# A gate tile cut into parts between the norms' passes, logit jobs interleaved with gate tiles, and a refitted step table in a selective-scan and mixture-of-experts kernel

## The chip, the cores and the metric

The kernel runs on one core of a Trainium2 chip. The metric is the time of one execution on the device in microseconds (us), as the median of several runs. Engines are named TensorE (PE in the rows, PEld for its weight loads), VectorE (DVE), ScalarE (ACT), GpSimd (POOL) and SyncE (SP, which here only issues transfers).

## The reference, cut to what matters

```python
xn = layernorm(x)                                    # x: 4 x 256 x 512
u, gate = split(xn @ W_in.T, 2)                      # 1024 channels each
u = silu(causal_conv4(u) + conv_b)
dt, Bm, Cm = split(u @ Wx.T, [32, 48])               # each rmsnormed
delta = softplus(dt @ Wdt.T + dt_bias)
# for every step t of 256, channel d of 1024, state n of 16:
state = exp(delta_t * A) * state + (delta_t * u_t) * B_t
y_t = sum over n of state * C_t
s = ((y + u * D) * silu(gate)) @ W_out.T
selected = argmax(xn @ gate_w.T + gate_b)            # 8 experts, one per token
g = silu(xn @ expert_w[selected].T + expert_b[selected])
out = x + s * g
```

All of it is fp32.

## The kernel before

The 4 batches of 256 steps and 1024 channels are cut into 32 units (a batch and 128 channels), two of which make a pair, and each unit into four chunks of 4 states: 128 chunks `q` of 128 x 1024 elements. A chunk goes through all engines: ScalarE writes the four exponentials `dA` into PSUM (L638), VectorE or GpSimd forms the product of `w = delta*u` with B (L846 on VectorE from a PSUM copy of w, L526 on GpSimd from SBUF), VectorE scans (L857), GpSimd multiplies by C (L535), and TensorE sums over states by adding transposes in PSUM (`sum_states`, L1064). Six state buffers go round, so a product waits for the sum of the chunk six earlier, which used its buffer. `POOLED_UNITS` lists the units whose second chunk gets its product on GpSimd.

All other work is cut into tasks, and a table by hand, `AT`, says at which chunk step each task stands; the tuple `FIRST` orders the tasks of one step. Every engine walks the same plan and issues its own part of each task, in that order, so each engine's queue is fixed. What happens before the first scan is step -1 and is written out as a list in `timetable`. The tasks that the texts speak of:

- T / TA: four transposes of a normalised token tile on TensorE, and their copy to `xnt` on ScalarE (L712). There are 8 token tiles.
- U / UA / UC: input projection of a pair, its first convolution tap on ScalarE (L727), the other taps on VectorE (L891). SU: silu of it.
- X, XS, XM, XR, XP, XN: dt, B, C of a batch and their norm; XN (VectorE) ends it.
- D / DX / DE / DP / DW / DM: delta of a pair: matmul with `wdt`, softplus on ScalarE (L796, then the two passes L811 and L813) and GpSimd, w, and w's copy to PSUM. Each D waits for XN of its batch.
- G / GA: a gate tile: four matmuls of 128x512 into one PSUM bank, `mp<-wg,xnt`, each two records in the trace, and its copy to `gt` (L750). SG: silu of a batch's gate.
- LG: the router's logits, four matmuls of 128x8 for every token tile, `mp<-gw,xnt`, here in two halves of four tiles (16 matmuls, 32 records). CH: the choice of expert on VectorE (L909 to L916); RT, RO, RP, SC: routing and scattering of the tokens.
- XT, XA, E, EV: an expert tile; Y: y times gate; B, BA: its transposes; O, OM, OA: the output projection of batches 0 to 2, OP to OF that of the last batch.
- WU: warm-up matmuls of 128x256 whose results nobody reads, two between the passes of the first norm and five after the transposes T 4 and T 5.

PSUM: `dA0` and `dA1` (two banks each), `wp`, `yp` and the two job banks `mp0` and `mp1`, which the jobs of `PE_KINDS` take in turns (`banks`); the logits hold one of the two from LG 0 to CH.

Of the kernel before, what the change touches and what calls it, by code (L numbers as in the profile page):

```python
# [145 lines left out]
LAST = CHUNKS + SUM + 3


def tasks_of(kind):
# [1147 lines left out]
```

## Time and profile before

| | |
|---|---|
| median of 3 runs (lowest, highest) | 536.41 us (534.94, 537.33) |
| the profiled execution, its time | 537.34 us |
| its span | 535.10 us |
| busy: VectorE, TensorE, GpSimd, ScalarE | 486.9, 452.9, 429.5, 372.9 us |
| mean granted TensorE clock | 0.918 |
| first scan starts | 39.28 us |
| products on VectorE, on GpSimd | 101, 27 |

Busy time is summed over an engine's instructions. TensorE's clock is given as a share of 2.4 GHz; 0.5 is the low level, and a value between is a mean over a stretch. The bracket at a row's end tells how long the engine had idled before that instruction and what ended it.

### The profile page before, as it was taken

What the parts mean: (1) busy time and instruction counts of PE and PEld (TensorE: products, weight loads), DVE (VectorE), ACT (ScalarE), POOL (GpSimd) and SP (SyncE); (2) the same over time, 40 slices, a digit from 0 to 9 for tenths busy, and PEclk for the clock granted to TensorE, in tenths of its full rate; (3) what the DMA queues carried; (4) which work ended last, traced back from release to release, by engine and by line L of the source; (5) the groups of instructions that cost most, each with busy time, mean ns of one, the idle gap of its engine ahead of it and who ended that gap; (6) DMA issues with size and microseconds to landing.
All of it is one profiled execution on the core that took longest, in us unless ns stands there. A gap on an engine that the chain in (4) does not pass through costs nothing. (4 is left out here: it accounts for less than half of the span.)

```text
span 535.1 us, 7064 instructions
## 1 busy us (share of the span) xinstructions
PE 452.9 (85%) x2206; PEld 330.5 (62%) x2206; DVE 486.9 (91%) x469; ACT 372.9 (70%) x807; POOL 429.5 (80%) x224
## 2 busy tenths in 40 slices
PE   6998999799898999988896787989877585855996
PEld 5865667465556557555665674857656474754764
DVE  3779369999998999999999999999999999899994
ACT  1465357776889856677999966867879766976550
POOL 1027435999967946999978999999889999999993
PEclk9995799899999999999997898999997777778899
DMA  8629402556337893346107610011002603000011
GB/s 272 259 93 399 160 0 80 181 198 251 118 138 238 316 347 104 126 149 234 43 0 259 235 42 0 21 59 41 1 2 82 253 21 101 16 2 0 11 69 40
DMA packets 21477, 66.39 MB, mean 124 GB/s; under 512 B 2784, under 2 KB 3040, under 8 KB 19264
## 3 DMA queue, kind: packets, MB, share of 16 engines
q1 hardware_dynamic: 18336, 57.02, 29.9%
q0 software_dynamic: 2256, 8.13, 4.3%
q10 hardware_dynamic: 848, 0.79, 0.5%
q8 instruction: 18, 0.29, 0.2%
q14 instruction: 19, 0.16, 0.1%
HBM read 53.74 MB, written 12.19 MB: 123 GB/s over the span
## 5 line engine op out<-in xcount | busy, mean ns | idle before, releaser
L535 POOL TENSOR_TENSOR st<-st,cb 128x1024 f32<-128x1024 f32 x127 | 297.4, 2359 | 46.3 <-DVE st L857 32.8
L857 DVE TENSOR_TENSOR_SCAN st<-dA,st 128x1024 f32<-128x1024 f32 x128 | 290.0, 2278 | 4.0 <-ACT dA L638 3.9
L638 ACT ACTIVATE dA<-dl,ch 128x255 f32<-128x255 f32 x512 | 212.2, 465 | 57.4 <-DVE st L857 56.7
L1064 PE MATMUL yp<-cst,st 128*128 128x128 f32 x1024 | 142.4, 295 | 18.1 <-POOL st L535 17.9
L1064 PEld LDWEIGHTS yp<-cst,st 128*128 128x128 f32 x1024 | 129.1, 154 | 30.1 <-POOL st L535 23.2
L846 DVE TENSOR_TENSOR st<-wp,bb 128x1024 f32<-128x1024 f32 x100 | 120.0, 1201 | 7.9 <-PE yp L1064 6.0
L1061 PE MATMUL mp<-wg,xnt 128*128 128x512 f32 x128 | 66.9, 672 | 2.0 <-ACT gt L750 1.3
L526 POOL TENSOR_TENSOR st<-wsb,bb 128x1024 f32<-128x1024 f32 x27 | 63.7, 2359 | 0.6 <-DMA bb<-bc_by_state 0.6
L1061 PE MATMUL mp<-shared,yd 128*128 128x256 f32 (+1 forms) x224 | 61.5, 430 | 2.4 <-issue 2.4
L1061 PE MATMUL mp<-shared,xgt 128*128 128x512 f32 x120 | 54.6, 598 | 3.5 <-ACT xgt L755 0.8
L1061 PEld LDWEIGHTS mp<-shared,yd 128*128 128x128 f32 x224 | 44.3, 204 | 13.7 <-issue 7.8
L1061 PE MATMUL mp<-xnt,wu 128*128 128x256 f32 x224 | 50.5, 381 | 0.3 <-DVE yr L1036 0.3
L1061 PEld LDWEIGHTS mp<-xnt,wu 128*128 128x128 f32 x224 | 42.0, 190 | 8.2 <-issue 1.9
L1061 PEld LDWEIGHTS mp<-wg,xnt 128*128 128x128 f32 x128 | 26.6, 218 | 32.5 <-issue 29.1
L891 DVE SCALAR_TENSOR_TENSOR ur<-mp,ch,ur 128x255 f32<-128x255 f32 (+2 forms) x84 | 33.9, 474 | 4.7 <-ACT ur L727 4.7
L1061 PEld LDWEIGHTS mp<-shared,xgt 128*128 128x128 f32 x120 | 21.6, 190 | 26.7 <-issue 22.9
L1064 PE MATMUL yp<-cst,ud 128*128 128x128 f32 x64 | 14.6, 315 | 26.3 <-DVE ygt L1031 26.3
L1064 PEld LDWEIGHTS yp<-cst,ud 128*128 128x128 f32 x64 | 8.2, 156 | 36.1 <-issue 35.6
L548 POOL TENSOR_TENSOR rstd<-mv,half 128x1 f32<-128x1 f32 x8 | 5.3, 668 | 30.5 <-DVE mv L874 30.5
L679 ACT ACT_TABLE_LOAD x21 | 26.9, 1283 | 0.4
L727 ACT ACTIVATE ur<-mp,ch 128x256 f32<-128x256 f32 x28 | 14.2, 558 | 16.8 <-PE mp L1061 16.8
L750 ACT ACTIVATE gt<-mp 128x512 f32<-128x512 f32 x16 | 9.4, 588 | 22.1 <-PE mp L1061 22.0
(126 smaller groups left out, 410.3 us busy)
## 6 DMA issues: line engine op xcount, KB each, us to landing
shared<-in_exp_w SPq DMA_DIRECT2D x15, 1024.0 KB, 5.1
bb<-bc_by_state SPq DMA_DIRECT2D x16, 512.0 KB, 5.0
cb<-bc_by_state SPq DMA_DIRECT2D x16, 512.0 KB, 6.4
tokens_by_expert<-xr POOLq DMA_DIRECT2D x1, 3840.0 KB, 15.3
fg<-tokens_by_expert SPq DMA_DIRECT2D x15, 256.0 KB, 5.9
ebr<-in_exp_b SPq DMA_DIRECT2D x15, 256.0 KB, 6.1
expert_rows<-yr SPq DMA_DIRECT2D x15, 256.0 KB, 2.1
shared<-in_x SPq DMA_DIRECT2D x8, 256.0 KB, 8.4
```

The costliest lines, as they stand in the source:

```text
L526: nc.gpsimd.tensor_tensor(state(q), wsb[:, (i % 2) * STEPS:(i % 2 + 1) * STEPS].unsqueeze(1).broadcast_to([P, NC, STEPS]), bb[:, c * CW:(c ...
L535: nc.gpsimd.tensor_tensor(st[:, q % R_STATE, :], st[:, q % R_STATE, :], cb[:, c * CW:(c + 1) * CW], ALU.mult).then_inc(cm_done, 1)
L548: nc.gpsimd.tensor_tensor(rstd[:, t[1]:t[1] + 1], mv[:, t[1], 1:2], half[:, 0:1], ALU.pow).then_inc(rstd_done, 1)
L638: last = nc.scalar.activation(dA[q % 2][:, n * STEPS + 1:(n + 1) * STEPS], dl[:, i % R_DELTA, 1:STEPS], ACT.Exp, scale=ch[:, j, at:at + 1])
L679: nc.scalar.preload_act_table_set(name)
L727: last = nc.scalar.activation(ur[:, (2 * p + h) % R_U, :], m[:, h * STEPS:(h + 1) * STEPS], ACT.Identity, scale=ch[:, j, TAPS - 1:TAPS], b ...
L750: nc.scalar.activation(gt[:, b % 2, tt, col:col + GW], m[:, 0:GW], ACT.Copy).then_inc(freed["G"], 1)
L846: nc.vector.tensor_tensor(state(q), w[:, (i % 2) * STEPS:(i % 2 + 1) * STEPS].unsqueeze(1).broadcast_to([P, NC, STEPS]), rows.rearrange("p ...
L857: nc.vector.tensor_tensor_scan(st[:, q % R_STATE, :], dA[q % 2][:, :], st[:, q % R_STATE, :], 0.0, ALU.mult, ALU.add).then_inc(scan_done, 1)
L891: ins = nc.vector.scalar_tensor_tensor(out=o[:, k:STEPS], in0=m[:, h * STEPS:(h + 1) * STEPS - k], scalar=ch[:, j, TAPS - 1 - k:TAPS - k], ...
L1061: return nc.tensor.matmul(o, l, r, start=start, stop=stop, skip_group_check=True)
L1064: return nc.tensor.matmul(o, src, ident, is_transpose=True, start=start, stop=stop, skip_group_check=True)
```

## The change

1. The warm-ups WU are gone. Gate tile (0, 0) is computed in four parts, one per contraction tile, in their places: one between X 0 and XM 0, three after T 5, into the bank `yp`. Its eviction GA stands after the first half of the softplus and ahead of the exponentials of chunk 0.
2. Logits are eight jobs, one per token tile. At step 0 jobs 0 to 3 alternate with the four parts of gate tile (0, 1), also in `yp`; at step 1 jobs 4 to 7 stand with the parts of (0, 2) in an `mp` bank. T 6 goes ahead of the first logit job; T 7 comes after the fourth pair, its copy TA 7 at step 1. The first sum of states, which writes `yp`, waits for the first two gate evictions.
3. Units 1, 15 and 27 leave `POOLED_UNITS`: 24 products on GpSimd.
4. Nearly all rows of `AT`, `FIRST` and `B_LOAD_AT` are refitted; of the table two lines are shown.

```diff
-POOLED_UNITS = (1, 3, 4, 5, 6, 7, 8, 10, 11, 12, 13, 14, 15, 16, 17, 18, 19, 20, 21, 22, 23, 24, 26, 27, 29, 30, 31)
-B_LOAD_AT = ((28, 27, 30, 31), (25, 28, 28, 26), (26, 31, 30, 28))
+POOLED_UNITS = (3, 4, 5, 6, 7, 8, 10, 11, 12, 13, 14, 16, 17, 18, 19, 20, 21, 22, 23, 24, 26, 29, 30, 31)
+B_LOAD_AT = ((28, 27, 28, 30), (25, 26, 26, 27), (28, 25, 27, 29))
...
-    "D": (2, 8, 14, 24, 30, 40, 47, 58, 62, 70, 77, 90, 95, 102, 110),
+    "D": (3, 8, 14, 26, 30, 39, 47, 55, 62, 70, 77, 89, 93, 102, 109),
...
-    "O": (59, 64, 74, 74, 85, 87, 93, 100, 107, 114, 119, 121),
+    "O": (62, 64, 72, 74, 85, 87, 93, 98, 107, 114, 118, 121),
...
-              ("LN", 4), ("LN", 5), ("LF", 4), ("LF", 5), ("X", 0), ("WU", 0), ("XS", 0), ("XM", 0), ("XR", 0),
-              ("T", 4), ("T", 5), ("WU", 1),
+              ("LN", 4), ("LN", 5), ("LF", 4), ("LF", 5), ("X", 0), ("G", 0, 0), ("XS", 0), ("XM", 0), ("XR", 0),
+              ("T", 4), ("T", 5), ("GP", 0, 0, 1), ("GP", 0, 0, 2), ("GP", 0, 0, 3),
               ("XP", 0), ("TA", 4), ("TA", 5), ("XN", 0), ("LN", 6), ("LN", 7), ("LF", 6), ("CL", 0),
-              ("D", 0), ("BB", 0), ("DX", 0), ("DP", 0), ("DW", 0), ("DM", 0)]
+              ("D", 0), ("BB", 0), ("DX", 0), ("GA", 0, 0), ("DP", 0), ("DW", 0), ("DM", 0)]
+    at[0] = [("T", 6), ("TA", 6), ("LG", 0), ("G", 0, 1), ("LG", 1), ("GP", 0, 1, 1), ("LG", 2), ("GP", 0, 1, 2),
+             ("LG", 3), ("GP", 0, 1, 3), ("T", 7)]
+    at[1] = [("TA", 7), ("GA", 0, 1), ("LG", 4), ("LG", 5), ("G", 0, 2), ("LG", 6), ("GP", 0, 2, 1), ("LG", 7), ("GP", 0, 2, 2),
+             ("GP", 0, 2, 3)]
+    at[2] = [("GA", 0, 2)]
...
                     if i:
                         pe.wait_ge(y_taken, i)
+                    else:
+                        pe.wait_ge(freed["G"], 2)
...
+            def gate_piece(m, b, g, k):
+
+                tt, col = divmod(g * GW, CHAN)
+                at = (TB * b + tt) * P
+                return mm(m[:, 0:GW], xnt[:, k, at:at + P], wg[:, k, col:col + GW], k == 0, k == KT - 1)
...
+                    if t[0] == "GP":
+                        _, b, g, k = t
+                        last = gate_piece(bank(("G", b, g)), b, g, k)
+                        if k == KT - 1:
+                            last.then_inc(filled["G"], 1)
                         continue
...
                         pe.wait_ge(freed["T"], TB * (b + 1))
+                        if n == 1:
+                            pe.wait_ge(freed["G"], 1)
+                        if (b, g) in SPLIT_GATES:
+                            gate_piece(m, b, g, 0)
+                            continue
```

TensorE's queue at steps 0 to 3, before. `mp<-gw,xnt` are logits, `mp<-cst,shared` the transposes T 6 and T 7, `mp<-wg,xnt` gate tiles, `mp<-nt,wdt` is D 1, and the `yp` rows are the first sums of states.

```order
L1061 MATMUL mp<-gw,xnt 128x8 x16
L1064 MATMUL mp<-cst,shared 128x128 x8
L1061 MATMUL mp<-wg,xnt 128x512 x4
L1061 MATMUL mp<-gw,xnt 128x8 x16
L1061 MATMUL mp<-wg,xnt 128x512 x4
L1061 MATMUL mp<-nt,wdt 128x256 x2
L1064 MATMUL yp<-cst,ud 128x128 x2
L1064 MATMUL yp<-cst,st 128x128 x16
```

The same place now, from the fourth logit job on (T 6 and three pairs of a logit job and a gate part stand ahead):

```order
L1064 MATMUL mp<-gw,xnt 128x8 x4
L1064 MATMUL yp<-wg,xnt 128x512
L1067 MATMUL mp<-cst,shared 128x128 x4
L1064 MATMUL mp<-gw,xnt 128x8 x8
L1064 MATMUL mp<-wg,xnt 128x512
L1064 MATMUL mp<-gw,xnt 128x8 x4
L1064 MATMUL mp<-wg,xnt 128x512
L1064 MATMUL mp<-gw,xnt 128x8 x4
L1064 MATMUL mp<-wg,xnt 128x512 x2
L1067 MATMUL yp<-cst,ud 128x128 x2
L1067 MATMUL yp<-cst,st 128x128 x16
L1064 MATMUL mp<-nt,wdt 128x256 x2
```

Single gate parts stand between the logit jobs, one whole gate tile less stands ahead of the first sum, and D 1 has moved behind the sums.

ScalarE's queue from the exponentials of chunks 2 and 3 on, before (L638 exponentials, L750 gate evictions, L796 softplus inputs, L727 first tap, L811 and L813 softplus passes):

```order
L638 ACTIVATE dA<-dl,ch 128x255 x8
L750 ACTIVATE gt<-mp 128x512
L638 ACTIVATE dA<-dl,ch 128x255 x4
L648 ACTIVATE ud<-ur,ch 128x256
L750 ACTIVATE gt<-mp 128x512
L796 ACTIVATE spx<-mp,ch 128x256 x2
L796 ACTIVATE dl<-mp,ch 128x256 x2
L638 ACTIVATE dA<-dl,ch 128x255 x4
L750 ACTIVATE gt<-mp 128x512
L638 ACTIVATE dA<-dl,ch 128x255 x4
L727 ACTIVATE ur<-mp,ch 128x256 x2
L811 ACTIVATE spx<-spx 128x512
```

and now, from the copy of T 7 on, behind the exponentials of chunk 2 (line numbers are three higher):

```order
L715 ACTIVATE xnt<-mp 128x4x128
L753 ACTIVATE gt<-yp 128x512
L641 ACTIVATE dA<-dl,ch 128x255 x4
L753 ACTIVATE gt<-mp 128x512
L641 ACTIVATE dA<-dl,ch 128x255 x4
L651 ACTIVATE ud<-ur,ch 128x256
L799 ACTIVATE spx<-mp,ch 128x256 x2
L799 ACTIVATE dl<-mp,ch 128x256 x2
L641 ACTIVATE dA<-dl,ch 128x255 x4
L814 ACTIVATE spx<-spx 128x512
L816 ACTIVATE spx<-spx 128x512
L641 ACTIVATE dA<-dl,ch 128x255 x4
```

The eviction of gate tile (0, 2) now stands ahead of the exponentials of chunk 4 (before, that of tile (0, 0) did), and the softplus passes ahead of those of chunk 6.

## Rows read from the trace of the kernel before

**Rows 1.** Busy time by stretch: us, then each engine's busy us, clock, DMA share.

```profile
39.28:60.00 20.72, 19.35 (x68) 12.96 (x69) 16.75 (x17) 10.13 (x24) 14.51 (x8) 0.58 0.91 349
...
60.00:80.00 20.00, 20.00 (x83) 12.64 (x82) 11.06 (x13) 10.54 (x24) 7.25 (x4) 0.95 0.09 26
```

**Rows 2.** VectorE's timeline of the opening: start us, us, instruction, idle before it.

```profile
56.91 0.23 DVE L909 TENSOR_TENSOR mp<-mp,rw 128x64 f32<-128x64 f32 x1 [3.40 <-PE mp L1061]
...
58.44 2.28 DVE L857 TENSOR_TENSOR_SCAN st<-dA,st 128x1024 f32<-128x1024 f32 x1
...
65.49 1.23 DVE L846 TENSOR_TENSOR st<-wp,bb 128x1024 f32<-128x1024 f32 x1 [4.77 <-PE yp L1064]
...
74.29 2.43 DVE L891 SCALAR_TENSOR_TENSOR ur<-mp,ch,ur 128x255 f32<-128x255 f32 x6 [3.58 <-ACT ur L727]
...
76.63 2.28 DVE L857 TENSOR_TENSOR_SCAN st<-dA,st 128x1024 f32<-128x1024 f32 x1
...
88.39 2.43 DVE L891 SCALAR_TENSOR_TENSOR ur<-mp,ch,ur 128x255 f32<-128x255 f32 x6 [0.44 <-ACT ur L727]
```

**Rows 3.** TensorE by stretch: us, busy, granted clock, DMA share, GB/s.

```profile
28.00:33.90 5.90, 5.70 (x28) 1.00 0.00 1
...
36.90:42.50 5.60, 5.60 (x33) 0.62 0.97 323
...
46.10:52.50 6.40, 6.38 (x8) 0.54 1.03 414
...
52.50:56.60 4.10, 4.10 (x33) 0.85 1.02 389
```

**Rows 4.** TensorE's timeline of the opening.

```profile
31.38 2.32 PE L1061 MATMUL yp<-cst 128*128 128x256 f32 x10
...
36.91 5.78 PE L1061 MATMUL mp<-gw,xnt 128*128 128x8 f32 x32
...
46.12 6.57 PE L1061 MATMUL mp<-wg,xnt 128*128 128x512 f32 x8 [0.69 <-ACT xnt L712]
...
52.52 4.25 PE L1061 MATMUL mp<-gw,xnt 128*128 128x8 f32 x32
...
62.98 1.13 PE L1061 MATMUL mp<-nt,wdt 32*128 32x256 f32 x4
...
66.06 3.60 PE L1061 MATMUL mp<-wg,xnt 128*128 128x512 f32 x8
...
69.50 3.62 PE L1061 MATMUL mp<-xnt,wu 128*128 128x256 f32 x16
...
72.95 1.04 PE L1064 MATMUL yp<-cst,st 128*128 128x128 f32 x8
```

**Rows 5.** ScalarE's timeline of the opening, then a group of the page.

```profile
37.47 1.67 ACT L638 ACTIVATE dA<-dl,ch 128x255 f32<-128x255 f32 x4 [0.49 <-POOL dl L556]
...
64.15 0.84 ACT L796 ACTIVATE spx<-mp,ch 128x256 f32<-128x256 f32 x2 [0.46 <-PE mp L1061]
...
65.59 1.68 ACT L638 ACTIVATE dA<-dl,ch 128x255 f32<-128x255 f32 x4
...
73.16 1.02 ACT L727 ACTIVATE ur<-mp,ch 128x256 f32<-128x256 f32 x2 [1.31 <-PE mp L1061]
...
74.07 0.62 ACT L811 ACTIVATE spx<-spx 128x512 f32<-128x512 f32 x1
...
L750 ACT ACTIVATE gt<-mp 128x512 f32<-128x512 f32 x16 | 9.4, 588 | 22.1 <-PE mp L1061 22.0
```

**Rows 6.** Groups by line: the products on VectorE and on GpSimd; busy us, mean ns.

```profile
L846 DVE TENSOR_TENSOR st<-wp,bb 128x1024 f32<-128x1024 f32 x100 | 120.0, 1201 | 7.9 <-PE yp L1064 6.0
...
L526 POOL TENSOR_TENSOR st<-wsb,bb 128x1024 f32<-128x1024 f32 x27 | 63.7, 2359 | 0.6 <-DMA bb<-bc_by_state 0.6
```

**Rows 7.** VectorE's timeline late in batches 1 and 3.

```profile
298.05 0.42 DVE L1031 TENSOR_TENSOR ygt<-yp,gt 128x256 f32<-128x256 f32 x1 [1.33 <-PE yp L1064]
...
463.29 2.29 DVE L857 TENSOR_TENSOR_SCAN st<-dA,st 128x1024 f32<-128x1024 f32 x1 [1.50 <-ACT dA L638]
```

More of the change, by code:

```diff
@@ L120 @@
     "RP": (6,),
[6 rows of a table removed]
[6 rows of a table added]
     "SF": (60, 85, 107),
[4 rows of a table removed]
[4 rows of a table added]
     "OR": (124,),
[8 rows of a table removed]
-}
-FIRST = ("FG", "LG", "T", "XM", "UA", "UC", "XR", "E", "XP", "TA", "DE", "XN", "DP", "O", "X", "G", "D", "OQ",
-         "XT", "SU", "RO", "OL", "BE", "EV", "GA", "OF", "OM", "XS", "BA", "BL", "B", "U", "DM", "RP", "DW", "OR",
-         "SC", "OP", "CH", "DX", "RT", "Y", "LN", "XA", "OA")
[5 rows of a table added]
+}
+FIRST = ("UA", "OQ", "FG", "OA", "OP", "XP", "XR", "XM", "XN", "E", "RO", "O", "DP", "BE", "OM", "UC", "D", "SU",
+         "EV", "OF", "X", "CH", "G", "DE", "GA", "OL", "BL", "DW", "BA", "XT", "SC", "B", "U", "DM", "RT", "OR",
+         "Y", "DX", "XA", "XS", "RP")
 LAST = CHUNKS + SUM + 3
+SPLIT_GATES = ((0, 0), (0, 1), (0, 2))
 def tasks_of(kind):
@@ L157, in tasks_of @@
         return [(kind, p) for p in late]
-    if kind in ("T", "TA"):
-        return [(kind, t) for t in range(TT - 2, TT)]
     if kind in ("X", "XS", "XM", "XR", "XP", "XN"):
@@ L164, in tasks_of @@
     if kind in ("G", "GA"):
-        return [(kind,) + t for t in tiles]
+        return [(kind,) + t for t in tiles if t not in SPLIT_GATES]
     if kind in ("O", "OM"):
@@ L197, in timetable @@
             put(q, *task)
-    for q in range(LAST + 1):
+    for q in range(3, LAST + 1):
         at[q].sort(key=lambda t: FIRST.index("SU" if t[0] in ("SG", "SF") else t[0]))
@@ L209 @@
 JOBS = [t for t in ORDER if t[0] in PE_KINDS]
-SPARE_BANKS = {("U", 2): "yp", ("U", 3): "wp", ("T", 2): "dA0 low", ("T", 3): "dA0 high", ("T", 5): "dA1 low"}
+SPARE_BANKS = {("U", 2): "yp", ("U", 3): "wp", ("T", 2): "dA0 low", ("T", 3): "dA0 high", ("T", 5): "dA1 low",
+               ("G", 0, 0): "yp", ("G", 0, 1): "yp"}
 WARM = (3, 1)
-WARM_BY_NORMS = (2, 5)
 def banks(jobs):
@@ L223, in banks @@
         b = 1 - last
-        if ("LG", 0) in bank and ("LG", 1) not in bank:
+        if ("LG", 0) in bank and ("LG", TT - 1) not in bank:
             b = 1 - bank[("LG", 0)]
@@ L227, in banks @@
             b = 1 - bank[("OP", 0)]
-        if t == ("LG", 1):
+        if t[0] == "LG" and t[1]:
             b = bank[("LG", 0)]
-        bank[t], before[t] = b, had[b] if t != ("LG", 1) else None
+        bank[t], before[t] = b, had[b] if t[0] != "LG" or t[1] == 0 else None
         had[b], last = t, b
@@ L915, in choose @@
                 link(nc.vector.tensor_reduce(s8[:, 1, :], score, AX.X, ALU.min))
-                nc.vector.tensor_tensor(v(oneh), score, by_tile(s8[:, 1, :]), ALU.is_equal).then_inc(freed["LG"], 2)
+                nc.vector.tensor_tensor(v(oneh), score, by_tile(s8[:, 1, :]), ALU.is_equal).then_inc(freed["LG"], TT)
             def route(m):
@@ L1014, in _ @@
                         dve.wait_ge(l_rw, 16)
-                        dve.wait_ge(filled["LG"], 2)
+                        dve.wait_ge(filled["LG"], TT)
                         choose(bank(("LG", 0)))
@@ L1105, in _ @@
                         continue
-                    if t[0] == "WU":
-                        pe.wait_ge(freed["U"], 3)
-                        warm(WARM_BY_NORMS[t[1]])
+                    if t[0] == "GP":
[3 more added lines that the diff above has]
+                            last.then_inc(filled["G"], 1)
                         continue
@@ L1167, in _ @@
                             pe.wait_ge(l_wg, 16)
-                        tt, col = divmod(g * GW, CHAN)
-                        at = (TB * b + tt) * P
+                            pe.wait_ge(freed["U"], 3)
                         pe.wait_ge(freed["T"], TB * (b + 1))
+                        if n == 1:
[3 more added lines that the diff above has]
+                            continue
                         for k in range(KT):
-                            last = mm(m[:, 0:GW], xnt[:, k, at:at + P], wg[:, k, col:col + GW], k == 0, k == KT - 1)
+                            last = gate_piece(m, b, g, k)
                     if t[0] == "LG":
@@ L1175, in _ @@
                             pe.wait_ge(l_gw, 16)
-                        for tt in range(n * TT // 2, (n + 1) * TT // 2):
-                            pe.wait_ge(freed["T"], tt + 1)
-                            for k in range(KT):
-                                last = mm(bank(("LG", 0))[:, tt * EXPERTS:(tt + 1) * EXPERTS], xnt[:, k, tt * P:(tt + 1) * P],
-                                          gw[:, k, :], k == 0, k == KT - 1)
+                        pe.wait_ge(freed["T"], n + 1)
+                        for k in range(KT):
+                            last = mm(m[:, n * EXPERTS:(n + 1) * EXPERTS], xnt[:, k, n * P:(n + 1) * P],
+                                      gw[:, k, :], k == 0, k == KT - 1)
                     if t[0] == "RT":
-                        pe.wait_ge(freed["LG"], 2)
+                        pe.wait_ge(freed["LG"], TT)
                         mm(m[:, 0:NE], cst[:, C_TRI:C_TRI + P], oneh[:, :], True, True)
```

73 rows, old and new, of the table AT are left out of this document.

## The prediction

> **What bounds the kernel now.** I read the stretches by stage first, then the engines' timelines of the opening, then the groups by line. After the opening VectorE sets the pace: each of the 128 chunks needs a scan and most need a product (VectorE 1.20 us, GpSimd 2.36 us for the same product) [rows 6]. The exception is the stretch from the first scan to about 77 us. The reader is to see there VectorE busy for 16.75 of 20.72 us and then for only 11.06 of 20, while TensorE is busy throughout [rows 1]. VectorE's timeline says what it waits for: 3.40 us before CH for the last logit job, 4.77 us before product 6 for the first sum of states on TensorE, 3.58 us before the first late convolution, which stands behind TensorE and ScalarE work [rows 2]. TensorE is slow there because of its clock: it granted 1.00 up to 33.9 us, 0.62 while the first 32 logit records ran, 0.54 under the first gate tile and 0.85 under the second 32 logit records [rows 3]; 1.00 is 2.4 GHz and the low level 1.2 GHz. So a logit half cost 5.78 and 4.25 us and a gate tile 6.57 us, against 3.60 us for the same tile at the full clock [rows 4].
>
> **The prologue (ends with scan 0).** Gate piece one takes the place of two warm-up matmuls, pieces two to four of five. Five warm-ups took 2.32 us, so two are 0.93; a piece at the full clock is 3.60 / 4 = 0.90 [rows 4]. The first swap costs nothing, the second 2.70 - 2.32 = 0.38 us at most, just ahead of D 0, which also waits for VectorE's norm. The gate weights are there: no transfer was under way from 28.0 us on (DMA share 0.00 [rows 3]). On ScalarE the tile's eviction, 0.59 us, now stands ahead of the first exponentials, which had idled 0.49 us for GpSimd [rows 5]: 0.1 us that lies beside the same delay. Between 0 and +0.4 I take the middle, **+0.2 us**.
>
> **The opening.** Logit jobs now stand alone, eight of four matmuls, alternating with gate pieces, and one whole gate tile has left for the prologue. The prices come from both sides. At the full clock a logit job is at most 4.25 / 4 = 1.06 us and a piece 0.90; at the half clock a logit job is 5.78 / 4 = 1.45 and a piece 6.57 / 4 = 1.64 [rows 4]. What no row shows is the clock that the alternation gets. The rows on pure logits show that TensorE, busy without a gap (5.60 of 5.60 us), loses the full clock all the same: 0.62 over 5.60 us is 1.3 us at the full level, 0.85 over 4.10 us is 2.9 us [rows 3]. The alternation is half gate pieces, nearer to the mixed stretch before 33.9 us that kept 1.00. I therefore take the full clock for the first four pairs, and let it fall 2.1 us after logit jobs 4 and 5 begin, which stand together with a transpose ahead of them (between the 1.3 and the 2.9).
>
> The walk, from 36.91 us [rows 4]: transpose 6 at 0.52 (half of the eight-flip sum, 1.04), four pairs at 1.96, transpose 7 at 0.52, two logit jobs at 1.06: 47.9 us. Then at the half clock two logit jobs and four pieces, 9.46 us: the gate tile ends at 57.4 and the last logit job 2 x 1.64 earlier, at 54.1.
> - VectorE is through scan 3 at 53.5 (56.91 less the idle of 3.40 [rows 2]) and has product 5 (now its own) until 54.7, so CH waits for nothing; it took 1.53 us [rows 2], to 56.2.
> - ScalarE's queue now has that gate tile's eviction **ahead of** the exponentials of chunk 4: 57.4 + 0.59 + 1.67 [rows 5] = 59.7. This is the added wait: behind it stand exponentials 4, and so scan 4, later than its 58.44. Scan 4 ends at 61.9, and product 6 follows at once; it had waited until 65.49.
> - TensorE: ten flips at half (0.26 each, twice the full price) end the first sum at 60.0, eight more at 61.6, D 1 (1.13) at 62.7. ScalarE: softplus inputs take 1.44 us after that (64.15 to 65.59, where the exponentials began [rows 5]), exponentials 5 run to 65.8, scan 5 to 68.0 and product 7 to 69.2 (2.28 and 1.20 us); the two softplus passes of 0.62 and exponentials 6 end at 68.7, the evictions for the convolution (1.02) at 69.8; U 4 at 3.6 after D 1 is in time.
> - The convolution runs 69.8 to 72.2, so scan 6 starts at 72.2 against 76.63: **-4.4 us**. From there VectorE idled only 0.44 us up to the next convolution at 88.39 [rows 2], so the shift is kept.
>
> The bounds by the same walk: at the full clock throughout, logits end at 51.8 and the tile at 53.6, CH ends at 56.2, D 1 at 57.1, the convolution begins at 64.1 and scan 6 at 66.5: -10.1. At half from 38.2 us on (where it fell before), logits end at 59.7, the tile at 62.9, scan 4 starts at 65.2, D 1 ends at 67.7 if the clock is back by the second sum, scan 6 starts at 77.2: +0.6.
>
> **Three products move to VectorE** (chunks 5, 61 and 109). Each costs it 1.20 us and frees 2.36 us of GpSimd [rows 6]. Chunk 5 is in the walk. Chunk 109 falls just ahead of scan 109, which idled 1.50 us for ScalarE's exponentials behind a long silu with two table loads; chunk 61 is shortly before the idle of 1.33 us at 298.05 [rows 7]. Both fit into that idle: **0**, and +2.4 if those idles are gone for other reasons; GpSimd's freed time is given no price, since VectorE is as full.
>
> **The rest of the table**: some 90 steps move by one to five chunks. Output job O 0,0,0, which stood on TensorE ahead of the sums that the 298.05 row waits for, goes from 59 to 62, past them. D 8 goes from 58 to 55, ahead of XN 2 (56) on which it waits; behind it on TensorE stand sums that nobody on VectorE needs for two chunks. The last output tile is issued one chunk earlier, at 125. On SP's queue three loads of the next batch's B rows come up to six chunks earlier, each waiting for a product; behind them there stand stores and residual loads with slack. The nearest rows for a gain or a loss are the two idles, 1.33 and 1.50 [rows 7]: -2.8 to +2.8. I take half of the first as gained, **-0.7**, since one such cause is visibly removed.
>
> **The sum**: +0.2 - 4.4 + 0 - 0.7 = -4.9 us. The profiled execution took 537.34 us (span 535.10), 0.93 above the median of 536.41. Against its own time that is 532.4; against the median, which the new median will be compared with, **531.5 us**.
>
> **A rule against the trace.** The rows show the clock falling under logit records although TensorE idled nowhere [rows 3]. The Trainium skill (TensorE: Matmul & The Clock Gate, section What's actually happening) has it the other way: the engine is throttled when idle, and activity releases it. By that rule the alternation, which has no gap, would keep the full clock and the time would be the first rival's. The trace does not agree with it for matmuls of 8 columns; whether it does for the mix no row shows.
>
> **The rivals.**
> 1. The clock holds through the alternation. For it: 1.00 in the mixed prologue. Against it: logit jobs 4 and 5 in a row. 536.4 + 0.2 - 10.1 - 0.7 = **525.8 us**.
> 2. The clock falls at the first logit job as before, since the jobs ahead of it are the same, and comes back once the tile is done: 536.4 + 0.2 + 0.6 - 0.7 = **536.5 us**, no change.
> 3. Slower: it falls there and, with only two pieces side by side instead of a whole tile (0.54 over 6.40 us [rows 3] means that only the last 0.5 us of a tile had the full clock back), stays low through the sums and U 4. Then both sums take 4.7 us, D 1 2.3, U 4 7.2: D 1 ends at 69.9, U 4 at 77.1, the convolution starts at 78.1, scan 6 at 80.5, +3.9: 536.4 + 0.2 + 3.9 - 0.7 = **539.8 us**. It decides from the point where the low clock outlasts 67 us.
> 4. The change does what it says, but the two late products and the moved steps find no idle: -4.4 + 0.2 + 2.4 + 1.0, **535.6 us**.
>
> **How the numbers follow.** About 0.5%, 2.7 us, is what a measurement of this kernel can tell from no change. Chances: the forecast 0.47 (its own range 529 to 534.5; 0.42 of it faster, 0.05 within 0.5%), rival 1 0.17 (all faster), rival 2 0.17 (0.01 faster, 0.13 same, 0.03 slower), rival 3 0.11 (0.02 same, 0.09 slower), rival 4 0.08 (0.07 same, 0.01 slower). That is 0.60 faster, 0.27 same, 0.13 slower. The range goes from 526.0, which takes in most of rival 1 with a small gain of the table less, to 538.0, which takes in rival 2 with its spread and leaves rival 3 out.
>
> **What would show it.** Right: granted clock near 1.00 from 37 to about 48 us, then lower until about 60; no idle on VectorE before CH; product 6 right behind scan 4; scan 6 at 71 to 74 us; VectorE's busy time up by about 3.6 us and GpSimd's down by 7.1. Each of these can fail by itself. Wrong: scan 6 before 69 us (rival 1) or after 76 (rivals 2 and 3), or scan 6 early and the end not, which would put the loss into the table (rival 4).

## The result, and the profile after

| | before | after |
|---|---|---|
| median (lowest, highest) | 536.48 us (534.94, 537.33), 4 runs | 529.67 us (528.03, 531.28), 4 runs |
| the profiled execution, its span | 537.34, 535.10 us | 531.28, 529.5 us |
| busy: VectorE, TensorE, GpSimd, ScalarE | 486.9, 452.9, 429.5, 372.9 us | 490.3, 443.4, 423.0, 375.3 us |
| first scan, scan 6 | 39.28, 76.63 us | 39.38, 67.93 us |

The changed kernel is faster: ratio 0.9876, 95% interval 0.9838 to 0.9914, or 6.8 us between the medians. In a second set of runs it took 529.19 us (7 runs) against 535.18: 0.990 (0.9866 to 0.9935). Line numbers of the changed kernel are three higher. Times are of executions in the faster of two states; of one kernel below, the tile not in the prologue, four of twelve executions were in the slower one (547.83 to 551.01 us, mean granted clock 0.90 to 0.91, the others 0.925 to 0.939) and are left out of its figures.

TensorE after, by stretch (length and busy time in us, records, granted clock, DMA share, GB/s); it answers to [rows 3]:

```profile
28.00:33.90 5.90, 5.90 (x22) 1.00 0.00 1
36.90:45.80 8.90, 8.90 (x58) 1.00 1.02 356
45.80:47.90 2.10, 2.10 (x15) 1.00 1.03 417
47.90:53.60 5.70, 5.70 (x19) 0.56 1.02 405
57.00:63.10 6.10, 6.10 (x35) 1.00 0.41 151
```

The rows show that four pairs of logit job and gate piece ran at 1.00, where before the clock was 0.62 from 36.9 us on, and that it fell nevertheless, after 47.9 us, while TensorE was busy for 5.70 of 5.70 us. TensorE's timeline after (start, length) gives the prices and the moment [rows 4]:

```profile
37.62 0.96 PE L1064 MATMUL mp<-gw,xnt 128*128 128x8 f32 x8
38.43 1.10 PE L1064 MATMUL yp<-wg,xnt 128*128 128x512 f32 x2
...
45.06 1.85 PE L1064 MATMUL mp<-gw,xnt 128*128 128x8 f32 x16
...
48.52 1.98 PE L1064 MATMUL mp<-wg,xnt 128*128 128x512 f32 x2
...
51.86 3.73 PE L1064 MATMUL mp<-wg,xnt 128*128 128x512 f32 x4
...
55.65 1.91 PE L1067 MATMUL yp<-cst,st 128*128 128x128 f32 x16
57.49 1.13 PE L1064 MATMUL mp<-nt,wdt 32*128 32x256 f32 x4
58.55 3.72 PE L1064 MATMUL mp<-xnt,wu 128*128 128x256 f32 x16
```

A pair takes 1.75 us (38.43 to 40.18 is the next gate piece). The clock falls during the piece that begins at 48.52, and is back when the sums begin at 55.41: 16 transposes' records in 1.91 us is the full-clock price (before, 8 took 1.04).

The two queues shown ahead of the prediction both hold two gate tiles between T 6 and the first sum, so it is not there that a tile is gone. The one that left for the prologue is the third, 3.60 us at 66.06 [rows 4], which stood between the first sums and U 4; now U 4 follows D 1 at once. Over the whole stretch from 36.9 to 62.3 us the granted clock went from 0.60 to 0.87 (before, then after):

```profile
36.90:62.30 25.40, 24.03 (x88) 0.60 0.87 323
36.90:62.30 25.40, 25.40 (x130) 0.87 0.89 335
```

U 4 ends at 62.27 us instead of 73.12, 10.9 us earlier. The tile is 3.6 of that; the clock, by these two shares of 25.4 us, is an estimated 6.9.

VectorE's timeline after, with the idle ahead in brackets [rows 2]:

```profile
57.81 2.29 DVE L860 TENSOR_TENSOR_SCAN st<-dA,st 128x1024 f32<-128x1024 f32 x1 [1.57 <-ACT dA L641]
60.02 1.20 DVE L849 TENSOR_TENSOR st<-wp,bb 128x1024 f32<-128x1024 f32 x1
61.80 2.29 DVE L860 TENSOR_TENSOR_SCAN st<-dA,st 128x1024 f32<-128x1024 f32 x1 [0.58 <-ACT dA L641]
...
65.59 2.43 DVE L894 SCALAR_TENSOR_TENSOR ur<-mp,ch,ur 128x255 f32<-128x255 f32 x6 [0.38 <-ACT ur L730]
67.93 2.28 DVE L860 TENSOR_TENSOR_SCAN st<-dA,st 128x1024 f32<-128x1024 f32 x1
...
74.75 0.42 DVE L1034 TENSOR_TENSOR ygt<-yp,gt 128x256 f32<-128x256 f32 x1 [1.25 <-ACT gt L777]
```

The idles before CH (3.40 us) and before product 6 (4.77) are gone, that of the convolution is 0.38 instead of 3.58. Two new waits stand there: scan 4 for the exponentials that the eviction of gate tile (0, 2) delays, and Y 0 for the silu of the gate (L777). ScalarE's rows for these two:

```profile
55.63 0.60 ACT L753 ACTIVATE gt<-mp 128x512 f32<-128x512 f32 x1 [6.94 <-PE mp L1064]
56.12 1.66 ACT L641 ACTIVATE dA<-dl,ch 128x255 f32<-128x255 f32 x4
...
72.70 1.91 ACT L777 ACTIVATE gt<-gt 128x2048 f32<-128x2048 f32 x1
```

The products, from the groups by line [rows 6]:

```profile
L849 DVE TENSOR_TENSOR st<-wp,bb 128x1024 f32<-128x1024 f32 x103 | 123.5, 1200 | 2.5 <-PE yp L1067 0.9 <-DMA bb<-bc_by_state 0.8 <-issue 0.5
L529 POOL TENSOR_TENSOR st<-wsb,bb 128x1024 f32<-128x1024 f32 x24 | 56.7, 2363 | 0.0
```

And the scan of chunk 109, which had idled 1.50 us [rows 7], now that its product runs on VectorE ahead of it:

```profile
457.92 2.29 DVE L860 TENSOR_TENSOR_SCAN st<-dA,st 128x1024 f32<-128x1024 f32 x1 [0.36 <-ACT dA L641]
```

Since VectorE runs its 128 scans in the same order in every version, the start of scan q, less its start before, shows at which chunk time is won or lost. A task that moved from behind scan q to ahead of it counts there as lost, too. The table is worked out from the scans' rows of each trace (us; the last column is the span). The experiments below refer to it.

| kernel | scan 0 | 6 | 15 | 30 | 60 | 63 | 127 | span |
|---|---|---|---|---|---|---|---|---|
| after | +0.1 | -8.7 | -6.3 | -5.7 | -4.5 | -6.3 | -5.4 | -5.6 |
| after, second profile | +0.2 | -11.4 | -9.2 | -8.5 | -7.0 | -8.7 | -9.6 | -9.9 |
| 27 products | 0.0 | -8.8 | -6.8 | -6.1 | -7.0 | -7.4 | -6.9 | -7.2 |
| no alternation | +0.4 | -8.4 | -6.0 | -6.1 | -3.1 | -4.9 | -4.1 | -4.3 |
| old opening | +0.4 | -1.1 | +1.1 | +1.0 | +3.3 | +1.6 | +1.0 | +0.7 |
| old table | +0.4 | -11.2 | -10.9 | -10.9 | -10.9 | -11.2 | -11.1 | -11.1 |
| old table, 24 products | +0.7 | -10.8 | -10.6 | -10.6 | -9.6 | -11.0 | -10.9 | -10.9 |
| old table, all alternating | +0.8 | -10.8 | -10.5 | -10.5 | -9.8 | -10.1 | -10.0 | -10.0 |
| old table, no alternation | -0.1 | -10.0 | -10.2 | -10.2 | -10.4 | -10.7 | -8.9 | -8.9 |
| old table, tile not in prologue | +0.5 | -4.0 | -4.1 | -4.1 | -4.1 | -3.0 | -1.1 | -1.1 |
| old order, new steps | 0.0 | -8.8 | -8.4 | -8.5 | -6.4 | -8.1 | -7.4 | -3.4 |
| old rows early | 0.0 | -8.8 | -9.0 | -9.0 | -7.2 | -8.9 | -9.6 | -9.9 |
| old rows late | +1.2 | -10.4 | -8.1 | -8.2 | -5.6 | -7.0 | -6.9 | -6.8 |

So in the profile after, the opening won 8.7 us, twice the forecast, and 3.1 us of it were lost again, most by scan 30. Of the 3.0 us up to scan 30, 0.4 are a Y (0.42 us) that moved from step 30 to 29 and so ahead of that scan; VectorE's idle time between scans 6 and 30 grew by 2.4 us, from 5.9 to 8.3.

### The profile page after: what moved, and what is told of

The parts are those of the page before. It is cut to its first block and busy times, and to the rows that moved or that the text cites. A ratio compares the mean times of both kernels' runs of the same rounds, so it can differ in the third digit from the quotient of the medians.

```text
span 529.5 us, 7039 instructions
## 1 busy us (share of the span) xinstructions
PE 443.4 (84%) x2192; PEld 323.5 (61%) x2192; DVE 490.3 (93%) x472; ACT 375.3 (71%) x809; POOL 423.0 (80%) x221
## 5 line engine op out<-in xcount | busy, mean ns | idle before, releaser
L641 ACT ACTIVATE dA<-dl,ch 128x255 f32<-128x255 f32 x512 | 212.5, 465 | 53.7 <-DVE st L860 53.6
L1067 PE MATMUL yp<-cst,st 128*128 128x128 f32 x1024 | 139.8, 293 | 19.1 <-POOL st L538 18.8
L1067 PEld LDWEIGHTS yp<-cst,st 128*128 128x128 f32 x1024 | 127.7, 153 | 30.0 <-POOL st L538 24.2
L849 DVE TENSOR_TENSOR st<-wp,bb 128x1024 f32<-128x1024 f32 x103 | 123.5, 1200 | 2.5 <-PE yp L1067 0.9
L1064 PE MATMUL mp<-wg,xnt 128*128 128x512 f32 x112 | 58.3, 666 | 3.4 <-ACT yd L764 2.5
L529 POOL TENSOR_TENSOR st<-wsb,bb 128x1024 f32<-128x1024 f32 x24 | 56.7, 2363 | 0.0
L1064 PEld LDWEIGHTS mp<-wg,xnt 128*128 128x128 f32 x112 | 22.6, 214 | 27.6 <-issue 23.0
L567 POOL TENSOR_TENSOR dl<-dl,spx 128x512 f32<-128x512 f32 x15 | 19.1, 1275 | 7.2 <-ACT spx L816 7.2
```

Of the source, the lines that this page charges most:

```text
L529: nc.gpsimd.tensor_tensor(state(q), wsb[:, (i % 2) * STEPS:(i % 2 + 1) * STEPS].unsqueeze(1).broadcast_to([P, NC, STEPS]), bb[:, c * CW:(c ...
L567: nc.gpsimd.tensor_tensor(d, d, spx[:, :], ALU.add).then_inc(delta_done, 1)
L641: last = nc.scalar.activation(dA[q % 2][:, n * STEPS + 1:(n + 1) * STEPS], dl[:, i % R_DELTA, 1:STEPS], ACT.Exp, scale=ch[:, j, at:at + 1])
L849: nc.vector.tensor_tensor(state(q), w[:, (i % 2) * STEPS:(i % 2 + 1) * STEPS].unsqueeze(1).broadcast_to([P, NC, STEPS]), rows.rearrange("p ...
L1064: return nc.tensor.matmul(o, l, r, start=start, stop=stop, skip_group_check=True)
L1067: return nc.tensor.matmul(o, src, ident, is_transpose=True, start=start, stop=stop, skip_group_check=True)
```

## The experiments

**27 products: are the three products free?** The changed kernel with before's list.

```diff
-POOLED_UNITS = (3, 4, 5, 6, 7, 8, 10, 11, 12, 13, 14, 16, ...
+POOLED_UNITS = (1, 3, 4, 5, 6, 7, 8, 10, 11, 12, 13, 14, 15, 16, ...
```

> The changed kernel with the three products (chunks 5, 61, 109) back on GpSimd, all else as changed. Theory (they fell into VectorE's idle time): no change, 529.7 us within 1 us; the idle before the scan of chunk 109 and near chunk 62 is back (0.4 to 1.5 us each) and VectorE's busy time is 3.6 us less. Rival 1 (VectorE is the bound and pays each): 2.4 us faster, 527.3 us. Rival 2 (GpSimd's freed 7 us is what counts): slower, 531.5 us or more.

Measured: 529.78 us (527.12 to 530.69), ratio 0.9884 (0.9842 to 0.9926): the same time. With product 5 back on GpSimd, VectorE simply waits longer at the same place, and the idle of batch 1 near chunk 61 is there as before (VectorE's timeline):

```profile
57.71 2.29 DVE L860 TENSOR_TENSOR_SCAN st<-dA,st 128x1024 f32<-128x1024 f32 x1 [2.69 <-ACT dA L641]
...
290.69 0.42 DVE L1034 TENSOR_TENSOR ygt<-yp,gt 128x256 f32<-128x256 f32 x1 [1.24 <-PE mp L1067]
```

2.69 is 1.12 more than the 1.57 after, about the product's 1.20. The products move into idle time, as forecast; the idle of 1.50 us ahead of scan 109 is back as well, and VectorE is busy for 3.5 us less. One thing doesn't fit: in the shift table this profile is 1.5 us ahead of the changed kernel's at scan 127, 0.7 of it won between scans 30 and 63 and 0.4 behind. The medians don't show that, and one pair of profiles whose clocks differ in the late stretches can't settle it. The second row says more: O 0,0,0 stands three steps later here as well, and yet an idle of nearly the same size stands where [rows 7] had 1.33 us, now for transposes on TensorE; after, product 61 fills it.

**No alternation: what does the interleaving give?** The changed kernel with four logit jobs in a row, then the tile, twice.

```diff
-("LG", 0), ("G", 0, 1), ("LG", 1), ("GP", 0, 1, 1), ("LG", 2), ("GP", 0, 1, 2), ("LG", 3), ("GP", 0, 1, 3)
+("LG", 0), ("LG", 1), ("LG", 2), ("LG", 3), ("G", 0, 1), ("GP", 0, 1, 1), ("GP", 0, 1, 2), ("GP", 0, 1, 3)
```

> The changed kernel with the same jobs at the same steps, but logit jobs 0 to 3 in a row and then the four parts of gate tile (0,1), and jobs 4 to 7 in a row and then the parts of (0,2). Theory (the alternation keeps TensorE's clock): the granted clock falls near 38 to 39 us, gate tile (0,2) ends near 60 us instead of 55.5, scan 6 starts near 73 us instead of 67.9, and the time is 3 to 6 us longer, 533 to 536 us. Rival (the gain is the tile that left for the prologue, and the order inside a step does not matter): 529.7 us within 1 us.

Measured: 532.23 us (529.62 to 534.79, 12 runs), ratio 0.994 (0.9908 to 0.9971), so 2.6 us slower than the changed kernel by the medians, with intervals that just overlap (0.9908 here, 0.9914 there). TensorE's windows:

```profile
36.90:45.80 8.90, 8.90 (x43) 0.68 0.99 352
45.80:53.60 7.80, 7.80 (x45) 0.93 1.02 411
36.90:62.30 25.40, 25.40 (x129) 0.87 0.88 328
```

The clock falls in the first half, as before, and is back for the second half, although four logit jobs stand in a row there, too; the changed kernel's profile has it the other way round, 1.00 and then 0.56. That is why scan 6 is at -8.4 here against -8.7, and not 5 us later as the theory had it: in this pair of profiles both pay for one low stretch, and only its place differs. From 36.9 to 62.3 us both have 0.87. Most of what the opening gives back of the clock (0.60 before) is thus there without the alternation; which other part of the new opening brings it, no run shows. Nor do these profiles place the 2.6 us: of the difference, 0.3 us stand at scan 6, nothing at scan 30, and 1.3 at the end.

**Old opening: does the table alone give anything?** Before's steps -1 to 2, with the refitted rows, order and products from step 3 on.

```diff
-        at[q].sort(key=lambda t: FIRST.index(...))
+        at[q].sort(key=lambda t: (FIRST if q < 3 else LATER).index(...))
```

> The kernel before with its own opening (steps -1 to 2, warm-ups, logits in two halves, chunk 5 on GpSimd) and the changed table, order and products from step 3 on. Theory (the opening carries the whole gain and the table is worth nothing by itself): scan 6 near 76.6 us and 536.5 us within 1.5 us. Rival 1 (the table costs the 3 us that were lost between scan 6 and the end): 539 to 540 us. Rival 2 (the table gains by itself): 534 us or less.

Measured: 536.99 us (532.1 to 539.93, 12 runs), ratio 1.0036 (1.0002 to 1.0069). The time is the theory's: the table by itself gains nothing and, by the ratio, costs about 2 us (0.1 to 3.7). In the shift table it goes from -1.1 at scan 6 to +1.1 at scan 15.

**Old table: the new opening alone.** The new lists for steps -1 to 2, D 1 at step 3 and chunk 5 on VectorE, with the products of chunks 61 and 109 on GpSimd and before's `AT`, `FIRST` and `B_LOAD_AT` for all else.

```diff
-    "D": (3, 8, 14, 26, 30, 39, 47, 55, 62, ...
+    "D": (3, 8, 14, 24, 30, 40, 47, 58, 62, ...
-FIRST = ("UA", "OQ", "FG", "OA", "OP", ...
+FIRST = ("FG", "LG", "T", "XM", "UA", ...
```

> The changed kernel's opening (steps -1 to 2, and D 1 at step 3; chunk 5 on VectorE) with the table, order and the products of chunks 61 and 109 of the kernel before. Theory (the opening carries the whole gain): 529.7 us within 1.5 us, scan 6 near 68 us. Rival 1 (the new table loses 3 us): 526.7 us. Rival 2 (the old table, made for the old opening, gives part of the gain back): 531.5 us or more.

Measured: **525.89 us** (525.55 to 527.84), ratio 0.9834 (0.9795 to 0.9873), below both kernels and near rival 1's time. Its TensorE window and VectorE's rows:

```profile
36.90:62.30 25.40, 24.35 (x141) 1.00 0.90 337
```

```profile
65.49 2.28 DVE L858 TENSOR_TENSOR_SCAN st<-dA,st 128x1024 f32<-128x1024 f32 x1
...
73.34 0.42 DVE L1032 TENSOR_TENSOR ygt<-yp,gt 128x256 f32<-128x256 f32 x1
```

The clock held throughout the opening, scan 6 stands at -11.2, and the shift is still -11.1 at the end: the old table keeps all that the opening wins. Y 0 waits for nothing, because the whole of RP stands ahead of it. This kernel differs from the changed one in three things: the table, the two late products and, in these profiles, the clock; the last four runs take them apart.

**Old table, all alternating.** Logit job 5 goes behind the first part of tile (0, 2), so that no two logit jobs stand side by side.

```diff
-("LG", 4), ("LG", 5), ("G", 0, 2), ("LG", 6), ("GP", 0, 2, 1), ("LG", 7), ("GP", 0, 2, 2), ("GP", 0, 2, 3)
+("LG", 4), ("G", 0, 2), ("LG", 5), ("GP", 0, 2, 1), ("LG", 6), ("GP", 0, 2, 2), ("LG", 7), ("GP", 0, 2, 3)
```

> The new opening with the old table (525.9 us), but logit job 5 moved behind the first part of gate tile (0,2), so that no two logit jobs stand side by side. Theory (where two logit jobs stand together the clock is at risk; in some executions it falls there): 0 to 2 us faster and a narrower spread. Rival (the clock already held with the old table, the pair is harmless): 525.9 us within 1 us.

Measured: 527.01 us (526.17 to 528.14), ratio 0.9848 (0.982 to 0.9876). No gain over 525.89, so the theory failed; with the clock at 1.00 in both profiles there was nothing left to win.

**Old table, tile not in the prologue.** The warm-ups are back, the three tiles are computed one place later, tile (0, 2) whole at step 3.

```diff
-("X", 0), ("G", 0, 0), ("XS", 0) ... ("T", 5), ("GP", 0, 0, 1), ("GP", 0, 0, 2), ("GP", 0, 0, 3),
+("X", 0), ("WU", 0), ("XS", 0) ... ("T", 5), ("WU", 1),
-    "G": (4, 5, 9, ...
+    "G": (3, 4, 5, 9, ...
```

> The new opening with the old table, but the seven warm-up matmuls back in the prologue and the gate tiles one later: tile (0,0) alternates with logits 0 to 3, (0,1) with 4 to 7, and (0,2) stands whole at step 3 ahead of D 1. Theory (part of the gain is one tile's time less on TensorE ahead of D 1): D 1 about 3.6 us later, scan 6 2 to 3.5 us later, 528 to 529.5 us. Rival (the alternation alone makes the gain): 525.9 us within 1 us.

Measured: 533.5 us (532.25 to 536.78, 8 runs), ratio 0.9965 (0.9937 to 0.9993), 0.0131 above the old-table kernel's, some 7 us; the profiled execution took 535.81 us. More than expected, and the trace says why: the tile ahead of D 1 costs its 3.6 us, and then its eviction, which this table puts at step 4 behind the softplus and the exponentials, keeps the `mp` bank from U 4. TensorE, and the convolution on VectorE behind it:

```profile
54.33 3.60 PE L1063 MATMUL mp<-wg,xnt 128*128 128x512 f32 x8
57.86 1.12 PE L1063 MATMUL mp<-nt,wdt 32*128 32x256 f32 x4
63.88 5.24 PE L1063 MATMUL mp<-xnt,wu 128*128 128x256 f32 x16 [4.90 <-ACT gt L752]
```

```profile
70.29 2.43 DVE L893 SCALAR_TENSOR_TENSOR ur<-mp,ch,ur 128x255 f32<-128x255 f32 x6 [4.72 <-ACT ur L729]
```

D 1 comes 3.4 us later than with the tile in the prologue (54.48 there), U 4 7.2 us later (56.66 there), and after 4.90 us without work it runs at a clock of 0.70 (5.24 us instead of 3.72). So the run confounds two things: about 3.4 of the 7.2 us at scan 6 are the tile, the rest is the place that I gave its eviction. It isn't the old place of that tile either: before, it stood behind D 1 and the first sums [rows 4].

**Old table, no alternation.** The lists of the second experiment on the old table.

> The new opening with the old table, with logit jobs 0 to 3 and 4 to 7 in a row ahead of gate tiles (0,1) and (0,2). Theory (alternation keeps the clock): the clock falls near 39 us and is back some 10 us later, the tiles end 3 us later, and the time is 2 to 4 us longer, 528 to 530 us. Rival (only the place of the tile matters): 525.9 us within 1 us.

Measured: 530.69 us (527.3 to 533.26, 10 runs), ratio 0.9926 (0.9894 to 0.9957), 4.8 us above the old-table kernel and 3.7 above the all-alternating one, which ran on the same chip and whose interval (up to 0.9876) lies below this one. So the alternation is worth time under the old table. The clock falls early again, to 0.81 in 36.9 to 45.8 us. Over the longer stretch it is 0.93, against 1.00 in the old-table kernel. TensorE's window and timeline:

```profile
36.90:62.30 25.40, 25.00 (x137) 0.93 0.89 332
```

```profile
37.45 3.64 PE L1062 MATMUL mp<-gw,xnt 128*128 128x8 f32 x32
40.94 5.38 PE L1062 MATMUL yp<-wg,xnt 128*128 128x512 f32 x8
...
46.59 3.64 PE L1062 MATMUL mp<-gw,xnt 128*128 128x8 f32 x32
50.09 3.68 PE L1062 MATMUL mp<-wg,xnt 128*128 128x512 f32 x8
```

The first row of logit jobs costs the same 3.64 us as the second; it is the tile behind it that pays (5.38 against 3.68). Twice out of two, then, the clock falls in the first row of logit jobs or in the tile behind it; in neither kernel does it fall in the second row. In ten profiles out of ten the alternation keeps it at 1.00 up to 45.8 us. The profile, of an execution at 527.96 us and so near the fastest, is 1.1 us behind the old-table kernel at scan 6, and loses 1.8 more behind scan 63. Where the slower executions lose the rest isn't shown.

**Old order, new steps.** The changed kernel with before's `FIRST` (the order of tasks in one step).

> The changed kernel with the old order of tasks inside a step and all step numbers as changed. Theory (the loss of the new table against the old one, 3.8 us, comes from the step numbers): 529.7 us within 1 us. Rival (it comes from the order inside a step, as Y 0 ahead of RP, where VectorE waits 1.25 us for the silu): 526 to 528 us.

Measured: 532.02 us (527.4 to 534.12, 11 runs), ratio 0.992 (0.989 to 0.995), no gain as a whole. The shift table parts it in two. From scan 6 to scan 30 the kernel loses 0.4 us where the changed one loses 3.0 and 2.9 in its two profiles; Y 0 doesn't wait. At the end it loses 4.0 between scan 127 and the end of the span. On TensorE two transposes of a Y (`wp<-cst,ygt`) now stand ahead of the last output job and wait for VectorE, and the job behind them runs at a clock of 0.75. TensorE's rows, then after's, where the job runs first, then VectorE's here:

```profile
512.45 0.44 PE L1065 MATMUL wp<-cst,ygt 128*128 128x128 f32 x2 [2.44 <-DVE ygt L1032]
512.73 7.01 PE L1062 MATMUL mp<-shared,yd 128*128 128x512 f32 x12
...
519.79 3.66 PE L1065 MATMUL yp<-cst,st 128*128 128x128 f32 x32
```

```profile
511.95 5.32 PE L1064 MATMUL mp<-shared,yd 128*128 128x512 f32 x12
517.10 0.38 PE L1067 MATMUL wp<-cst,ygt 128*128 128x128 f32 x2
```

```profile
523.49 0.42 DVE L1032 TENSOR_TENSOR ygt<-yp,gt 128x256 f32<-128x256 f32 x1 [5.26 <-PE yp L1065]
```

After, that wait is 0.91 us. The 2.44 us and the 1.69 by which the job is longer make up the loss. By this profile the early loss is one of order, not of step numbers; at the end the new order is the better one. Neither the theory's time nor the rival's was met.

**The change again, and the table in two halves.** Four kernels side by side on one chip: the changed kernel; old rows and old order below step 34 with the refitted ones above; the complement; and the old-table kernel with 24 products.

> The changed kernel once more, to stand beside the next three on the same chip. Theory (the refitted table costs about 4 us against the old one under the new opening): about 529.7 us again, some 3 to 4 us above the third kernel of this set. Rival (the 3.8 us between them were the clock's luck in a handful of executions): 526 to 528, within 1 us of the third kernel.

> The changed kernel with the old table's step numbers and order for every task below step 34, the refitted ones from there on. In the changed kernel's trace the shift of the scans shrinks from -8.7 us at scan 6 to -5.7 at scan 30 and is -5.6 at the end, so the loss lies below step 34. Theory (the early rows carry the table's loss): 526 us, and the scans stay 10 to 11 us ahead of before from scan 6 to the end, if the clock holds until 53 us. Rival (it is spread, or it is the late rows): 528 to 530.

> The complement: refitted step numbers and order below step 34, the old ones from there on. Theory (early rows carry the loss): 529.5 us, as the changed kernel, with the idle of about 1.2 us ahead of Y 0 and the shrinking shift up to scan 30. Rival (late rows): 526.

> The new opening with the old table as in the earlier run of that kind, and all three products on VectorE (24 on GpSimd) instead of one. Theory (the late products cost VectorE 1.20 us each but lie beside idles that the old table still has, 1.00 us at scan 62 and 1.49 at scan 109): 526 us, within 0.7 us of that run's 525.9. Rival (they find no cover): 528.3, by 2.4 us more.

```diff
-        at[q].sort(key=lambda t: FIRST.index(...))
+        at[q].sort(key=lambda t: (FIRST if q < 34 else LATER).index(...))
```

| | median (lowest, highest) | ratio, interval |
|---|---|---|
| the change again | 529.19 us (527.01, 531.58) | 0.990 (0.9866 to 0.9935) |
| old rows early | 526.33 us (525.71, 528.32) | 0.9847 (0.981 to 0.9884) |
| old rows late | 530.74 us (527.93, 532.01) | 0.9912 (0.9886 to 0.9938) |
| old table, 24 products | 528.21 us (526.02, 531.0) | 0.9884 (0.9843 to 0.9924) |

The changed kernel's second profile is of its fastest execution, 527.01 us. Its windows, and VectorE's rows:

```profile
47.90:53.60 5.70, 5.70 (x37) 1.00 1.03 404
```

```profile
65.20 2.28 DVE L860 TENSOR_TENSOR_SCAN st<-dA,st 128x1024 f32<-128x1024 f32 x1
...
72.48 0.42 DVE L1034 TENSOR_TENSOR ygt<-yp,gt 128x256 f32<-128x256 f32 x1 [1.46 <-ACT gt L777]
...
99.20 2.29 DVE L860 TENSOR_TENSOR_SCAN st<-dA,st 128x1024 f32<-128x1024 f32 x1 [0.56 <-POOL st L529]
106.96 0.69 DVE L1039 TENSOR_TENSOR yr<-mp,ebr 128x512 f32<-128x512 f32 x1 [1.03 <-PE mp L1064]
```

The same program kept the full clock this time, and scan 6 came 2.7 us earlier than in the first profile (65.20 against 67.93). The early loss is the same: 2.9 us from scan 6 to scan 30, beginning with Y 0, which waits 1.46 us for the silu. By its median, 529.19 us, the kernel is back at the theory's time, but only 1.0 us above the old table with 24 products, where 3 to 4 were expected (2.9 above old rows early).

With old rows below step 34 the clock fell in the profile (0.57 from 47.9 to 53.6 us) and scan 6 stands at -8.8, but nothing is lost up to scan 30 and the span ends at -9.9, as the second profile of the change does with the clock held. With refitted rows below 34, Y 0 waits 1.46 us again and 2.2 us are lost from scan 6 to 30. So the **early rows carry the loss**, by the traces step by step and by the medians, 2.9 us below and 1.6 above the change (the intervals of single ratios overlap). In the last one of the four the late products, of chunks 61 and 109, cost no more than they fill: the first shows as 1.0 us between scans 30 and 60 and is regained by scan 63, and with the second the idle of 1.49 us before scan 109 in the old-table kernel becomes 0.36. By its trace it ends 0.2 us behind that kernel, by its median 2.3 us, with intervals that overlap; 528.21 is the rival's number (528.3). They are free in the trace and not settled in the times.

## Why the prediction was right, and where its steps were not

The time came to 529.67 us against 531.5, inside the range, and faster as forecast. Two steps failed in opposite directions, so part of the agreement is luck.

- **Prologue, +0.2**: right. The first scan is at +0.10 us, TensorE busy for 5.90 of 5.90 us at 1.00 from 28.0 to 33.9.
- **The place where the clock falls**: right in the first profile (during the piece from 48.52 us, forecast 47.9), wrong in the second, where it never fell. Of ten profiles with the alternation, of nine kernels, it fell there in four and held in six. The forecast gave the held clock, rival 1, 0.17; by the runs this is at least as likely as the other.
- **The walk from there, -4.4**: too small by 4.3 us even in the profile in which the clock fell, where scan 6 started at 67.93 us and not at 72.2. Two terms were mis-sized. I priced a pair at 1.96 us, from upper bounds; it takes 1.75, and with the later fall the tile ends at 55.6 instead of 57.4. And I let the low clock last through the first sums, "ten flips at half (0.26 each)" and eight more, 4.2 us; they took 2.08 us, 55.41 to 57.49, at the full clock. With that D 1 ended at 58.6 (62.7), the convolution began at 65.59 (69.8). The forecast's own sum is off there, too: eight flips at its 0.26 are 2.1 us, and it entered 1.6; with 2.1 its scan 6 would have been at 72.7. The order of the waits was the forecast's: CH for nothing, product 6 right behind scan 4, scan 4 for the eviction ahead of its exponentials (57.81, forecast 59.7).
- **The condition that I had written down for rival 1, scan 6 before 69 us**, was met in a profile with the clock down, so it didn't tell the cases apart; the granted clock of 47.9 to 53.6 us does.
- **Three products, 0**: right by the medians of the changed table (529.78 and 529.67 us) and by the traces of the old one (0.2 us), not settled by the old table's medians. Chunk 109 fills the idle ahead of its scan and chunk 61 that near 298 us [rows 7]. Busy time moved by +3.4 on VectorE and -6.5 on GpSimd (forecast +3.6 and -7.1).
- **The table, -0.7**: the wrong sign. Between scan 6 and the end the new table, with the two late products, cost 3.1 us in one profile and 1.5 in the other, against 0.1 for the old table under the same opening. I priced it from the two idles that the trace of before showed and didn't ask which new waits a reordered step can make. So "the shift is kept" failed behind scan 6. (The table's moved entries are 111, by up to six steps, not some 90 by up to five.) The largest wait found comes from the order inside step 6: Y 0 now stands between RO and RP, two runs of short operations, and waits for a silu that ends at 74.6 us; where the whole of RP stands ahead of Y 0, as in the old-table kernel, VectorE has work until the silu is done. And the one gain that I counted as visibly caused, that of O 0,0,0, was none: with 27 products an idle of 1.24 us is still there.
- **Rivals.** Rival 1's time of 525.8 us is the old-table kernel's, 525.89, but by other terms: the opening gave 11.2 us where the rival had 10.1, and the table none of the 0.7. Its held clock is real, and the changed kernel has it in some executions. Rival 4 named the right place for the loss (scan 6 early, the end less so) with 1.0 us for the moved steps; they took more, and of the 2.4 us that it charged for the products the traces show 0.2 (old table) to 1.1 (changed table). Rivals 2 and 3 occurred in no profile of the alternating kernels: the clock never fell at the first logit jobs, and in the four in which it fell between 47.9 and 53.6 us it was back for the first sums. In one of the others, the old table with 24 products, it fell behind them (U 4 took 5.41 us there).
- **The sum**: -4.9 forecast; in the first profile -8.7 to scan 6 and +3.1 behind it, -5.6 in span; in the second -11.4 and +1.5, -9.9.

The rule that was weighed, the Trainium skill's (TensorE: Matmul & The Clock Gate, section What's actually happening), would have given the held clock in every execution. The trace does not agree: 0.56 from 47.9 to 53.6 us with TensorE busy for 5.70 of 5.70 us.

What stays open: why the clock falls in one execution and holds in another; which part of the new opening, other than the alternation, brings the clock from 0.60 to 0.87; and which of the refitted early moves besides Y 0 and RP cost the rest of the 2.9 us, some 1.0 to 1.3 when the Y that moved ahead of scan 30 is taken off (a scan that waits 0.56 us for GpSimd's product, expert tiles 1.03 to 1.58 us late). Moving RP alone ahead of Y wasn't tried.

## What to carry to other kernels

Interleaving short matmuls with long ones held a clock here that was lost, at the first of two places, when the short ones stood in a row; measure it in more than one execution, since the same program may keep or lose it, and over the whole stretch, since the low level may only have changed its place. A refitted order is to be judged by the shift of one repeated instruction against the trace of before, chunk by chunk: here it showed at once that the opening won up to 11 us and that the new table, which moved 111 entries, gave some of it back within the next 24 chunks. Of a reordered step, ask of each instruction what it now waits for and which work that wait used to hide behind.

## What the runs showed of the hardware that was not expected

- The granted clock came down although TensorE had no gap: 0.68 and 0.81 from 36.9 to 45.8 us in the two kernels whose logit jobs stand in a row, busy 8.90 of 8.90 us in both. A second, equal row a few microseconds later ran at the full clock in both (four jobs in 3.64 us).
- With the alternation it is 1.00 from 36.9 to 45.8 us in all ten profiles, and then from 47.9 to 53.6 us either 0.56 to 0.57 (four) or 1.00 (six). The four began early, with the first scan at 39.24 to 39.38 us, and the six at 39.45 to 40.49. That is a coincidence in ten profiles, not a cause that was shown; two of them are the same program.
- The clock falls elsewhere, too, and differs between executions. In the first profile after, an output job that followed 2.56 us without work on TensorE took 5.29 us, in a stretch at 0.66, and a convolution waited 1.36 us for what stands behind it; in the second the same job followed 2.55 us without work, took 3.72 us at 1.00, and the convolution didn't wait. Windows and TensorE's timeline of the first:

```profile
300.00:305.00 5.00, 3.60 (x9) 0.66 0.34 112
```

```profile
301.40 5.29 PE L1064 MATMUL mp<-shared,yd 128*128 128x256 f32 x16 [2.56 <-DVE fg L1047]
```
